# Load staging, block sums and mask sums in the start of a LayerNorm, masked-weight and mixture kernel

### What does this kernel compute?

```python
xn = layernorm(x)                                  # 8 x 2048 rows of 4096
bm = mask.reshape(Nb, 32, Kb, 32).sum(axis=(1, 3)) > 0
attn = einsum('bsk,nk->bsn', xn, weight * blockwise(bm)) + bias
ffn = einsum('bsi,oi->bso', xn, W) + b
q, k = xn @ Wq.T, xn @ Wk.T                        # 8 experts of 32
w = softmax((q * k).sum(-1) / sqrt(32))            # over the 8 experts
h = einsum('bsi,eri->bser', xn, A)                 # rank 16
out = x + attn + ffn + einsum('bse,bser,eor->bso', w, h, Bm)
```

### What was edited?

- Masks of chunk 0 are loaded and summed two at each of tiles 3 to 8 and one at each of 9 to 12 (before: one at 4 to 7 and 12 to 15, two at 8 to 11). They may use the lent buffers, and x may use a lent buffer up to the tile just before the one that owns it (before: one tile less).
- The block sums of chunk 0 are made at step 14 of the first part, in the other half of bank 7, and the first mix follows on the last transpose; scores stand between the mixes.
- The last group of gen_h comes after all of gen, and only the matmul into its bank waits for its result.
- Loads of Wq, Wk and A are issued in portions between the first tiles.
- A square root ahead of the tiles on ScalarE.
- The mask sums of chunk 1 go between the first 7 evictions (before: in steps 7 to 11), and the block sums of chunk 1 are made in step 14 (before: 13).

```diff
--- before.py
+++ after.py
@@ -31,7 +31,7 @@
 
 def masks_of(ti):
 
-    return 0 if ti < 4 else 2 if 8 <= ti < 12 else 1
+    return 2 if 3 <= ti <= 8 else 1 if 9 <= ti <= 12 else 0
 
 
 def applied(s):
@@ -54,10 +54,10 @@
     uses = [0] * (NSTG + NLENT)
     count = 0
 
-    def put(piece, sem, value):
+    def put(piece, sem, value, tile=NT):
+
         nonlocal count
-        open_to = [b for b in range(NSTG + NLENT)
-                   if b < NSTG or piece[0] == "x" and piece[1] < 4 * lent_tile(b) - 4]
+        open_to = [b for b in range(NSTG + NLENT) if b < NSTG or tile < lent_tile(b)]
         b = min(open_to, key=lambda i: last[i][0])
         uses[b] += 1
         slot_of[piece], use_of[piece], wait_for[piece] = b, uses[b], last[b][1]
@@ -67,9 +67,9 @@
     m = 0
     for ti in range(NT):
         for s in range(4 * ti, 4 * ti + 4):
-            put(("x", s), *applied(s))
+            put(("x", s), *applied(s), ti)
         for _ in range(masks_of(ti)):
-            put(("m", 0, m), "v_mask", m + 1)
+            put(("m", 0, m), "v_mask", m + 1, ti)
             m += 1
     for c in range(NCH):
         if c:
@@ -90,14 +90,19 @@
             11: range(13, 16)}.get(sigma, ())
 
 
+def blocks_step(c):
+
+    return 14 if c == 0 else 13
+
+
 def groups_at(step):
 
     c, sigma = divmod(step, 16)
     out = []
     if sigma <= 5 and 1 <= c < NCH:
         out.append((c, sigma + 2))
-    if sigma in (13, 14) and c + 1 < NCH:
-        out.append((c + 1, sigma - 13))
+    if 0 <= sigma - blocks_step(c) <= 1 and c + 1 < NCH:
+        out.append((c + 1, sigma - blocks_step(c)))
     return out
 
 
@@ -258,12 +263,11 @@
 
         @blk.gpsimd
         def _(g):
-            for s in range(4):
-                g.wait_ge(S["st%d" % SLOT["x", s]], 16 * USE["x", s])
-            for i in range(8):
+            def qk_load(i):
                 g.dma_start(WR.ap()[:, i * 2048:(i + 1) * 2048], wqk_d[i])\
                     .then_inc(S["qw%d" % i], 16)
-            for i in range(2):
+
+            def wh_load(i):
                 g.dma_start(WR.ap()[:, (8 + i) * 2048:(9 + i) * 2048], wh_d[i])\
                     .then_inc(S["hw%d" % i], 16)
 
@@ -298,7 +302,18 @@
 
             for r in range(NT):
                 squares(r)
+                if r == 0:
+                    for s in range(4):
+                        g.wait_ge(S["st%d" % SLOT["x", s]], 16 * USE["x", s])
+                    for i in range(4):
+                        qk_load(i)
+                if r == 1:
+                    for i in range(4, 8):
+                        qk_load(i)
                 normalise(r)
+                if r == 2:
+                    wh_load(0)
+                    wh_load(1)
             g.wait_ge(S["v_x"], NSUB)
             bias_load(0)
             g.wait_ge(S["v_post"], NT)
@@ -365,6 +380,9 @@
                 a.activation(WH.ap()[:, gi * 512:(gi + 1) * 512], bank(5), AF.Identity, bias=0.0,
                              scale=1.0).then_inc(S["a_h"], 1)
 
+            a.wait_ge(S["c_qm"], 16)
+            a.activation(sd_t, qm_sb.ap()[:, 0:4], AF.Sqrt, bias=0.0, scale=1.0)\
+                .then_inc(S["a_sq"], 1)
             for r in range(NT):
                 own_stats(r)
                 a.wait_ge(S["p_m"], r + 1)
@@ -422,7 +440,7 @@
                 v.wait_ge(S["a_m2"], r + 1)
                 v.scalar_tensor_tensor(var_t, pairs2(st_ps(r))[:, 1, :], EPS, m2s,
                                        op0=ALU.add, op1=ALU.subtract).then_inc(S["v_var"], 1)
-                v.wait_ge(S["a_sq"], r + 1)
+                v.wait_ge(S["a_sq"], r + 2)
                 v.reciprocal(rstd_t(r), sd_t).then_inc(S["v_rc"], 1)
                 v.wait_ge(S["v_rc"], r + 1)
                 v.scalar_tensor_tensor(nmr_t(r), pairs2(st_ps(r))[:, 0, :], -1.0, rstd_t(r),
@@ -462,7 +480,7 @@
                 v.wait_ge(S["p_bd"], c + 1)
                 if c >= 2:
                     v.wait_ge(S["v_mul"], 16 * (c - 1))
-                v.tensor_scalar(bme(c), bank(7)[:, 0:256], 0.0, None, op0=ALU.is_gt)\
+                v.tensor_scalar(bme(c), bank(7)[:, 256:512], 0.0, None, op0=ALU.is_gt)\
                     .then_inc(S["v_bme"], 1)
 
             def mix(c, j):
@@ -506,15 +524,16 @@
                     mask_sum(0, m)
                     m += 1
                 factors(r)
+            blocks_on(0)
             turn(NT - 1)
+            mix(0, 0)
             scores(11)
+            mix(0, 1)
             scores(12)
-            blocks_on(0)
-            mix(0, 0)
+            mix(0, 2)
             scores(13)
-            mix(0, 1)
             scores(14)
-            mix(0, 2)
+            mix(0, 3)
             scores(15)
             sc3 = sc.rearrange("p (t e) -> p t e", e=8)
             ex3 = ex.rearrange("p (t e) -> p t e", e=8)
@@ -523,7 +542,7 @@
             v.wait_ge(S["v_sm"], 1)
             v.tensor_tensor(sc3, sc3, mx_t.broadcast_to((128, 16, 8)), op=ALU.subtract)\
                 .then_inc(S["v_sub"], 1)
-            mix(0, 3)
+            mix(0, 4)
             v.wait_ge(S["a_exp"], 1)
             v.tensor_reduce(z_t, ex3, axis=AX.X, op=ALU.add).then_inc(S["v_sm"], 1)
             v.wait_ge(S["v_sm"], 2)
@@ -534,7 +553,7 @@
                            [list(zr_t.ap[0]), [1, 16], [0, 8], [0, 16]])
             v.tensor_tensor(wexp.rearrange("p (t e r) -> p t e r", t=16, e=8), ex_b, zr_b,
                             op=ALU.mult).then_inc(S["v_wx"], 1)
-            for j in range(4, NJ):
+            for j in range(5, NJ):
                 mix(0, j)
                 if j in (8, 11):
                     half = 0 if j == 8 else 1
@@ -545,14 +564,19 @@
                         .then_inc(S["v_wh"], 1)
             for j in range(FIRST):
                 evac(j)
+                mask_sum(1, 2 * j)
+                mask_sum(1, 2 * j + 1)
+            mask_sum(1, 14)
+            mask_sum(1, 15)
             for step in range(FIRST, NTILE + 7):
                 if step - 7 >= FIRST:
                     evac(step - 7)
                 c, sigma = divmod(step, 16)
                 if c + 1 < NCH:
-                    for j in pieces_at(sigma):
-                        mask_sum(c + 1, j)
-                    if sigma == 13:
+                    if c >= 1:
+                        for j in pieces_at(sigma):
+                            mask_sum(c + 1, j)
+                    if sigma == blocks_step(c):
                         blocks_on(c + 1)
                 for cc, gi in groups_at(step):
                     mix(cc, 2 * gi)
@@ -607,7 +631,7 @@
                 if c >= 1:
                     t.wait_ge(S["v_bme"], c)
                     t.wait_ge(S["v_wh"], 2)
-                t.matmul(bank(7)[:, 0:256], bd_sb.ap(), MS.ap(), start=True, stop=True)\
+                t.matmul(bank(7)[:, 256:512], bd_sb.ap(), MS.ap(), start=True, stop=True)\
                     .then_inc(S["p_bd"], 1)
 
             def turn_w(half):
@@ -640,27 +664,30 @@
 
             t.wait_ge(S["c_qm"], 16)
             join_stats(0)
-            for step in range(NT + 4):
+            for step in range(NT + 3):
                 for part in (1, 2, 3):
                     if 0 <= step - part < NT:
                         gen(step - part, part)
-                if step == NT:
+                if step == NT - 2:
                     t.wait_ge(S["c_ld"], 32)
-                    t.wait_ge(S["v_rs"], NT)
                     blocks(0)
-                if step >= 4:
+                if 4 <= step < NT:
                     gen_h(step // 4 - 1, step % 4)
                 if step + 1 < NT:
                     join_stats(step + 1)
                 if step < NT:
                     gen(step, 0)
 
+            for part in range(4):
+                gen_h(3, part)
             t.wait_ge(S["v_post"], NT)
-            t.wait_ge(S["a_h"], 4)
+            t.wait_ge(S["v_rs"], NT)
             for u in range(12):
                 t.wait_ge(S["v_mix"], u + 1)
                 for two in range(2):
                     for j in range(FIRST):
+                        if u == 0 and two == 0 and j == 5:
+                            t.wait_ge(S["a_h"], 4)
                         main(j, u, two)
                 if u == 7:
                     turn_w(0)
@@ -674,7 +701,7 @@
                         main(j, u, two)
                 low_rank(j)
             for step in range(FIRST, NTILE + 7):
-                if step % 16 == 13 and step // 16 + 1 < NCH:
+                if step // 16 + 1 < NCH and step % 16 == blocks_step(step // 16):
                     blocks(step // 16 + 1)
                 for gi in range(7, -1, -1):
                     j = step - gi
```

### What did one profiled run look like?

How to read it: one execution, slowest core, us unless ns; L and a number is a source line. 1 busy time by engine, 2 the same in 40 slices (tenths; PEclk the granted TensorE clock), 3 DMA queues, 4 the chain that set the end, 5 groups by cost and what they waited for, 6 DMA issues and landing times.

```text
span 1183.1 us, 14908 instructions; the slowest of 8 cores (1172.4 to 1183.3 us)
## 1 busy us (share of the span) xinstructions
PE 1082.0 (91%) x4920; PEld 485.2 (41%) x4920; DVE 677.8 (57%) x767; ACT 126.8 (11%) x215; POOL 247.9 (21%) x230
## 2 busy tenths in 40 slices
PE   0469986996689999999999999999999999999998
PEld 0124432442334444444444444444444444444443
DVE  2447874565557646764766477556665665665001
ACT  3467764100000000000000000000000000000000
POOL 3112221001201222112312222121113121212122
PEclk9879997997889999999999999999999999999999
DMA  7999963798788998999799989989998899887223
GB/s 194 228 293 293 277 216 126 223 256 274 243 290 290 323 291 265 313 332 308 240 329 321 289 272 333 331 248 289 331 312 269 291 321 310 272 296 264 72 72 107
DMA packets 106268, 313.60 MB, mean 265 GB/s; under 512 B 12112, under 2 KB 13264, under 8 KB 106192
## 3 DMA queue, kind: packets, MB, share of 16 engines
q1 hardware_dynamic: 64800, 234.98, 61.6%
q10 hardware_dynamic: 37008, 67.19, 16.3%
q0 software_dynamic: 4384, 10.49, 5.7%
HBM read 285.34 MB, written 33.55 MB: 270 GB/s over the span
## 4 chain that ended last, share of the span: by engine, by line
PE 79%; DMA 11%; DVE 3%; issue 2%; ACT 2%; POOL 1%; SPq 1%; POOLq 0%; DVEq 0%; ACTq 0%
PE PS L628 70%; PE PS L582 4%; DMA XN<-xs 3%; DMA STG<-xs 2%; DMA STG<-mask 2%; PE PS L638 2%; DMA STG<-wf 2%; PE PS L598 1%; ACT WH L335 1%; DMA R<-xr 1%; DVE MS L456 1%; SPq L239 1%; ACT WH L339 1%; DMA out<-R 1%; DVE WR L488 1%
## 5 line engine op out<-in xcount | busy, mean ns | idle before, releaser
L628 PE MATMUL PS<-WR,XN 128*128 128x512 bf16 x4096 | 912.0, 380 | 13.9 <-DVE WR L488 11.4
L628 PEld LDWEIGHTS PS<-WR,XN 128*128 128x128 bf16 x4096 | 401.1, 98 | 501.6 <-issue 24.3
L318 POOL TENSOR_TENSOR R<-R 128x512 f32<-128x512 f32 x128 | 184.0, 1438 | 686.8 <-DMA R<-xr 686.8
L495 DVE TENSOR_TENSOR R<-PS,R 128x512 f32<-128x512 f32 x128 | 88.2, 689 | 290.3 <-PE PS L638 199.2
L488 DVE TENSOR_TENSOR WR<-STG 128x1024 bf16<-128x1024 f32 x128 | 173.1, 1352 | 77.1 <-DMA STG<-wf 62.2
L475 DVE TENSOR_TENSOR STG<-STG,BME 128x1024 f32<-128x1024 f32 x128 | 168.9, 1319 | 19.2 <-DMA STG<-wa 17.2
L456 DVE TENSOR_REDUCE MS<-STG 128x16 bf16<-128x1024 int32 x128 | 149.8, 1211 | 20.6 <-DMA STG<-mask 20.3
L582 PE MATMUL PS<-WR,XN 128*128 128x512 bf16 x512 | 128.6, 414 | 4.3 <-DMA WR<-wqk 4.3
L582 PEld LDWEIGHTS PS<-WR,XN 128*128 128x128 bf16 x512 | 53.6, 107 | 72.8 <-issue 24.5
L569 PE MATMUL PS<-SMALL,qm_sb 128*128 128x8 f32 x32 | 7.2, 298 | 64.2 <-ACT WH L339 39.0
L638 PE MATMUL PS<-R,WH 128*128 128x512 bf16 x128 | 48.8, 381 | 0.0
(11 more groups left out here) (45 smaller groups left out, 202.3 us busy)
## 6 DMA issues: line engine op xcount, KB each, us to landing
STG<-mask SPq DMA_DIRECT2D x128, 512.0 KB, 7.7
STG<-wa SPq DMA_DIRECT2D x128, 512.0 KB, 7.4
STG<-wf SPq DMA_DIRECT2D x128, 512.0 KB, 6.2
R<-xr ACTq DMA_DIRECT2D x128, 256.0 KB, 7.3
out<-R ACTq DMA_DIRECT2D x128, 256.0 KB, 6.4
XN<-xs SPq DMA_DIRECT2D x36, 512.0 KB, 10.1
STG<-xs SPq DMA_DIRECT2D x28, 512.0 KB, 8.8
WR<-wqk POOLq DMA_DIRECT2D x8, 512.0 KB, 25.3
```

The costliest lines, as they stand in the source:

```text
L318: g.tensor_tensor(xres(j), xres(j), bias_c(c), op=ALU.add)\
L495: v.tensor_tensor(xres(j), bank(j % 7), xres(j), op=ALU.add)\
L628: return t.matmul(bank(j % 7), xn[:, ti, u % NJ, two, :], wc[:, u % RING, two, :], start=(u % NJ == 0 and two == 0), stop=False)
```

### How long did it take before?

| | before |
|---|---|
| median of 3 runs | 1185.33 us (1182.86 to 1187.06) |
| the profiled execution | 1185.36 us, span of its slowest core 1183.3 us |
| TensorE busy (PE) | 1082.0 us, 91% |
| VectorE busy (DVE) | 677.8 us, 57% |
| GpSimd busy (POOL) | 247.9 us, 21% |
| ScalarE busy (ACT) | 126.8 us, 11% |
| DMA | 313.60 MB, mean 265 GB/s |
| chain that ended last | PE 79%, DMA 11%, DVE 3% |

### Did it help?

Change in run time: -1.0%.

| | before | after |
|---|---|---|
| median time | 1186.2 us | 1173.3 us |
| ratio, with 95% interval | | 0.9897 [0.9868, 0.9927] |
| spans of the eight cores (profiled execution) | 1172.4 to 1183.3 us | 1154.4 to 1172.0 us |

What follows compares the result with a forecast made beforehand. Where the change acts, loads were taken to bound the kernel; behind 345 us TensorE sets the pace. Terms 12 + 6 + 11 - 4 = 25 us off 1185 gave 1160 us, range 1146 to 1174.

Steps and rivals of the forecast that it cites:

- the first two terms: First part: late tile and mask loads run ahead, first weights 12 us earlier; chunk 0's weight stream: fewer empty gaps, 6 us.
- the third: Chunk 1's mask sums: sums between evictions and block sums one step later cut TensorE's 12.3 us wait, 11 us gained.
- half of the unused DMA share at the last tiles: 165 to 206 us: 41 x (0.93 - 0.42) = 21 us unused; half, less early masks' cost, gives 12 us.
- counter-case: First part: early masks delay every middle tile (11 us by tile 7), evictions wait behind mask loads; 1193 us; slower 0.07.
- The term given back: Chunk 1: weights wanted some 28 us earlier, by loads sharing the DMA with residuals and results; 4 us subtracted.

### Why the forecast direction was right and half of the amount was missing

The forecast was 25 us, to 1160: 12 from loads that run ahead in the first part, 6 from an earlier weight stream, 11 from the wait for block sums, less 4 given back. The kernel took 1173.3 us instead of 1186.2, just inside the stated range of 1146 to 1174. In the mean of the eight cores of the profiled executions the first two terms brought 5.1 us instead of 18, the third 15.2 instead of 11, and 5.2 were given back instead of 4. That half of the amount came is partly luck: the third term made up for a third of what the first two lacked.

**The main cause of the gain: TensorE's wait for the block sums of chunk 1, removed.** With only the mask sums of chunk 1 put between the first evictions (VectorE's additions that empty TensorE's finished sums) and their block sums made a step later, and nothing else of the change, the kernel took 1174.7 us, ratio 0.986 [0.979, 0.993] to before; the whole change has 0.990 [0.987, 0.993]. With everything but that, it took 1184.2 us, ratio 0.996, and the wait stood at 13.5 us again, mean of the cores. The forecast of 11 us for this term was too small: with this part alone the low-rank matmul of tile 7, the first mark behind these block sums, came 15.4 us earlier (334.4 to 319.0, mean of the cores). The wait itself was 13.0 us in that mean, and the matmuls behind it also ran slowly: on the profiled core 31 took 8.72 us before, 32 take 7.07 without the wait.

**The step that failed: that half of the unused DMA share at the last tiles would turn into 12 us earlier weights, and that an earlier stream ends earlier by as much.** The two terms came to 18 us; 5.1 were measured at the end of the weight stream, which the first low-rank matmul marks (280.5 to 275.4 us, mean of the cores). The forecast's own sum does not give the 12 either: half of 21 us is 10.5, before the cost of the early masks is taken off. One weight piece was issued 17.0 us earlier, but the second, with which the stream begins, only 4.7 (201.1 to 196.4, mean of the cores). Three things stood in the way.

- The masks moved to tiles 3 and 4 stand ahead of x pieces in a stretch that is bound by loads (DMA share 0.99 from 60 to 80 us). Tile 4's statistics came at 81.9 us instead of 78.2, mean of the cores, although the first tile was 3.4 us early. The forecast named this delay as its counter-case, priced at 11 us by tile 7, and put an unstated cost for it into its sum. The delay is not made up later, because from tile 5 on TensorE sets the pace at 9.4 us per tile: the unused DMA share late in the first part is a time in which TensorE, not the DMA, is behind. With the masks two tiles later (two at each of tiles 5 to 12), nothing else changed, tile 4 came at 77.9, the first main matmul at 219.1 instead of 223.6, the first low-rank matmul at 270.9 instead of 275.4, and the kernel took 1161.6 us.
- The last tile still waits for buffers that hold the tile before it (7.5 us on the profiled core). Spreading tiles 13 and 14 over lent and other buffers took that wait down to 0.7 us in the mean of the cores and made one of 4.3 at tile 13, with slow matmuls behind it; tile 15's statistics came no earlier (193.8 us against 193.0) and the first main matmul moved by 1.5 us. In that one other distribution the wait only moved.
- The weight stream did start 10.6 us earlier (sixth issue 218.2 to 207.6 us, mean of the cores), and the pause between second and sixth piece shrank by 5.9 us (17.1 to 11.2), close to the 6 forecast. But it did not end as much earlier: its end kept its distance to TensorE's start. TensorE's main matmuls started only 4.9 us earlier: from the statistics of tile 15 on it has 30.6 us of its own matmuls to do first, without a wait. From the first main to the first low-rank matmul it took 52.0 us before and 51.7 after, and 51.7 to 52.2 in four further variants that leave this stretch alone, whether the sixth piece was issued 10.4 or 16.0 us ahead of the first main matmul. Two ties of VectorE, which frees the buffers, to TensorE show in the traces. It stands for the exponentials (3.1 us, 1.1 before), which ScalarE has behind its copy of TensorE's last gen_h group, and for the transposes of the softmax weights (8.3 us, 3.5 before, mean of the cores). With the products that use these transposes moved three mixes later, the stretch took 48.0 us, 3.7 less; without the new first part the same edit gave 1.9 us. So that stand is in part an old cost and explains at most some 2 us of the 5.1 that the stream lost. The rest, the exponentials among it, was read from the traces and not tested; its cause stays open.

**The term given back was right in kind and nearly in size.** Forecast were 4 us, because chunk 1's weights are wanted earlier while residuals and results use the same DMA. TensorE's waits for evictions rose from 1.5 to 5.6 us in the mean of the cores, 3.5 of it from the end of the weight stream to the end of chunk 1. The evictions wait for residual loads, whose landing took 7.7 us after against 7.4 before (median of the eight cores). Over all eight kernels the two go together: 7.4 us of landing with waits of 1.5 us, 7.4 to 7.5 with 2.5 to 4.5, 7.7 with 5.0 and 5.6. The Trainium skill, "DMA: Bandwidth & Descriptors", section "Issuing engines are not separate DMA queues", says that transfers issued by different engines run on the same 16 DMA engines and interleave. The trace is in line with it: the residuals are issued by ScalarE, masks and weights by SyncE, and both landed later after (masks of chunks 1 to 7 in 7.8 us instead of 7.6); no run here separates the two. Chunk 1's part alone has these waits too (5.0 us). They fall unevenly on the cores, 1.9 to 11.2 us, and the core with 11.2 ended last: that is why 15.1 us in the mean of the cores are 11.3 in the span of the slowest core of that execution. From the low-rank matmul of tile 7 to the end, all kernels take 842 to 844 us once these waits are taken off (mean of the cores; 843.9 - 1.5 before, 849.1 - 5.6 after).

Still open: why these waits were only 2.5 to 3.0 us with the masks later, and with the products later (with the new first part or without it), in all of which the same part of chunk 1 runs. About 3 us of those kernels' gains hang on it.

### What carries over to other kernels?

An idle share of the DMA is worth something only if loads, and not another engine's pace, are what the stretch waits for: divide the stretch by its tiles and see which engine's time per tile it equals. Where a load-bound start runs into a stretch paced by an engine, every load put ahead in the start is paid in full at the end, and loads that nobody wants yet belong behind the point where the engine takes over. When a producer is started earlier, ask when the consumer can first use it, and look for the waits in the producer's own program order that tie it to the consumer: here an earlier start of the weights by 10.6 us ended them 5.1 us earlier, about as much as TensorE started earlier; and when a wait on the critical engine is removed, count the slow matmuls behind it too.

### What did the runs show of the hardware?

- The matmuls behind a wait run slowly for some us, and in these rows what that costs does not grow with the wait, so a short wait can cost almost double. In the kernel with the loads of tiles 13 and 14 spread over lent and other buffers, a wait of 3.17 us was followed by 32 matmuls in 9.90 us, 2.8 us more than the 7.07 of those before; with the masks two tiles later, a wait of 5.82 us was followed by 32 in 9.99 us; before the change, one of 12.25 us by 31 in 8.72 us. For the first of these the granted clock of the 20 us around the wait was 0.83:

```profile
140.00:160.00 20.00, 19.43 (x91) 8.79 (x92) 15.22 (x33) 15.57 (x29) 5.52 (x8) 1.00 0.61 203
160.00:180.00 20.00, 16.83 (x65) 7.10 (x64) 12.64 (x29) 14.91 (x24) 5.51 (x8) 0.83 0.77 234
```

  These are stretches of that kernel: busy us (count) of PE, PEld, DVE, ACT and POOL, then the granted clock, DMA share and GB/s. The Trainium skill, "TensorE: Matmul & The Clock Gate", section "What's actually happening", says that the clock has two levels, 1.2 and 2.4 GHz, and that activity releases the throttle. The rows agree as far as they go: the clock is 1.00 in the stretch in which TensorE is busy for 19.43 of 20 us and falls in the one with the wait; 0.83 is a mean over both levels.
- The waits for evictions vary from core to core by a factor of six in one execution (1.9 to 11.2 us) although all cores run the same program on the same amount of data. The core with 11.2 us ended last, at 1172.0 us, while the mean of the eight was 1163.2: in a time that is that of the slowest of eight, such a wait can count by its largest value.
